# A streamed first attention pass, folded batch norms, and a cast on GpSimd, in a stack of four graph layers

## What was changed

A step of the first pass is now a block and a pair of heads: two tiles, in one of three pairs of buffers (the third is the buffer that held x transposed). The tiles are moving operands, as in the second pass; the row sums come from extra products with 32 columns of ones, four of them in four quarters of the output partitions. Only the first half of x transposed and the first head are needed ahead of the first tile; the remaining node products and f1 rows are computed between the steps ("fill"). The first pair's row sums and its normalisation, the degree sums and the product of two later weights are placed inside the second half of the pass. The adjacency blocks are rounded to bf16 by GpSimd. The encoder's batch norms are no longer applied to the data: the first scales the encoder's weights and its bias, the second the head weights behind the second pass. Half of the elu behind the second pass is placed ahead of its end; the self loops move into the wait of the last batch norm.

```diff
             for t in range(NB):
+                pool.wait_ge(adj_in[t % 2], 16 * (t // 2 + 1))
+                pool.tensor_copy(adj_t[:, t, :], adj_row[:, t % 2, :]).then_inc(adj_cast, 1)
...
-                    v.wait_ge(adj_in[k // 2], 16 * m + 16)
-                    v.tensor_copy(row, adj_row[:, k // 2:k // 2 + 1, :]).then_inc(adj_cast, 1)
...
+        tiles = [[att[:, 0, :], att[:, 1, :]], [att[:, 2, :], att[:, 3, :]], [early[:, 0, :], early[:, 1, :]]]
...
+            def tanh(t, h2):
...
+                if t >= SLOTS:
+                    act.wait_ge(att_done, t - SLOTS + 1)
+                    if h2:
+                        act.wait_ge(spilled[t % SLOTS], 16 * (t // SLOTS))
+                h = 2 * pair + h2
+                act.activation(tiles[t % SLOTS][h2], f1[:, h, :], ACT.Tanh, scale=0.5,
+                               bias=f2_half[:, j, h:h + 1]).then_inc(tanh_done, 1)
...
+            for t in range(STEPS):
+                for h2 in range(2):
+                    tanh(t, h2)
+                for h2 in range(2):
+                    exp(t, h2)
...
+            for t in range(STEPS):
+                if t < NB:
+                    v.wait_ge(adj_cast, t + 1)
+                mask(t, 0)
+                if t == NB:
+                    take_raw()
+                mask(t, 1)
+                if 1 <= t <= 10:
+                    keep_fill(2 * t + 2)
+                    keep_fill(2 * t + 3)
...
+            def attend(t):
...
+                for g in range(2):
+                    pe.wait_ge(mask_done, 4 * t + 3 + g)
+                    for n in (2 * g, 2 * g + 1):
+                        for h2 in range(2):
+                            h = 2 * pair + h2
+                            pe.matmul(ps[h2 * D:(h2 + 1) * D, n, :], yh[:, j, h * D:(h + 1) * D],
+                                      tiles[t % SLOTS][h2][:, n * CH:(n + 1) * CH], start=j == 0, stop=j == NB - 1,
+                                      skip_group_check=True)
+                    for q in range(4):
+                        n, h2 = 2 * g + q // 2, q % 2
+                        mm = pe.matmul(ps[32 * q:32 * q + 32, 4 + 2 * pair + g, :], ones_f[:],
+                                       tiles[t % SLOTS][h2][:, n * CH:(n + 1) * CH], start=j == 0, stop=j == NB - 1,
+                                       skip_group_check=True)
+                mm.then_inc(att_done, 1)
...
+            for t in range(STEPS):
+                attend(t)
+                if t < 10:
+                    fill(2 * t + 4)
+                    fill(2 * t + 5)
...
+            power = bn_variance(bn_measure(xc, 2 * NC - 1, heads_first=True))
+            step(bn_affine(power, G_ENC, B_ENC, bn_a, bn_b))
+            for c in range(FB):
+                v.tensor_scalar(w_enc[:, c, :], w_all[:, W_ENC, c, :], bn_a[:, c:c + 1], None, ALU.mult).then_inc(enc_scaled, 1)
+            v.wait_ge(shift_full, 1)
+            v.tensor_tensor(enc_bias[:], par[:, BIAS_ENC, :], ps[:, 7, 0:FB], ALU.subtract).then_inc(enc_bias_ready, 1)
+            mask_even(1)
+            power = bn_variance(encode_join())
...
-            batchnorm(feat_1, G_ENC, B_ENC, last)
-            mask_even(0)
...
-            last = elu_join("enc", feat_2, feat_1, measure=True)
-            batchnorm(feat_2, G_ENC2, B_ENC2, last)
...
+            feature_product("enc", w_enc, xc, first=enc_ready)
+            for i in range(NC - 1):
+                pe.wait_ge(elu_done, FB * (i + 1))
+                for k in (2 * i, 2 * i + 1):
+                    pe.wait_ge(kept["enc"], k + 1)
+                    to_nodes(k)
+            combine(0)
+            pe.wait_ge(elu_done, 8)
+            for k in (6, 7):
+                pe.wait_ge(kept["enc"], k + 1)
+                to_nodes(k)
...
+            elu_join("yw", yT, None, heads_first=True, chunks=range(NC), early_tmp=True)
             take_pair(1)
-            self_loops(ALU.add)
-            elu_join("yw", feat_2, None, heads_first=True)
-            last = elu_join("dec", feat_1, feat_2, measure=True)
-            batchnorm(feat_1, G_DEC, B_DEC, last)
+            elu_join("yw", yT, None, heads_first=True, chunks=range(NC, 2 * NC))
+            last = elu_join("dec", feat_1, yT, measure=True)
+            batchnorm(feat_1, G_DEC, B_DEC, last, meanwhile=lambda: self_loops(ALU.add))
```

More of the change, by code:

```diff
@@ L236, in chunk_bank @@
             return FB * ((i + 2) % NC)
[L238 to L243, removed]
         STEPS = 2 * NB
+        FILLS = 24
+        PASS = 2 * STEPS
+        MASKS = 4 * STEPS
+        EMB_MEASURED = 2 * NG + 2
+        SPILLS = [len(range(k, STEPS, SLOTS)) for k in range(SLOTS)]
         block = ctx.enter_context(nc.Block())
@@ L263, in _ @@
[L263 to L274, removed]
@@ L371, in attention @@
[L371 to L407, removed]
@@ new lines, in tanh @@
+            def tanh(t, h2):
+                pair, j = divmod(t, NB)
+                if t == 0 and h2 == 0:
+                    act.wait_ge(kept["f1"], NC)
+                elif t == 0:
+                    act.wait_ge(f1_kept, NC)
+                elif j == 0:
+                    act.wait_ge(fill_kept, 16 + NC * (h2 + 1))
+                if j % 2 == 0 and h2 == 0:
+                    act.wait_ge(f2_kept, 8 * pair + j // 2 + 1)
+                if t >= SLOTS:
[5 more added lines that the diff above has]
+                               bias=f2_half[:, j, h:h + 1]).then_inc(tanh_done, 1)
@@ L409, in even_tanh, with exp @@
+            def exp(t, h2):
+                act.wait_ge(tanh_done, 2 * t + h2 + 1)
+                tile = tiles[t % SLOTS][h2]
+                act.activation(tile, tile, ACT.Exp, scale=0.5).then_inc(exp_done, 1)
             def even_tanh(u):
                 pair, j = divmod(u, NB)
-                if u >= 4:
+                if u < 2:
+                    act.wait_ge(att_done, STEPS - 2)
+                    act.wait_ge(spilled[2], 16 * SPILLS[2])
+                elif u == 2:
+                    act.wait_ge(elu_done, 8)
+                elif u == 3:
+                    act.wait_ge(full["emb"], 8)
+                    act.wait_ge(var_ready, EMB_MEASURED)
+                else:
@@ L420, in even_exp, with elu_parts @@
                 act.activation(even_tile(u), even_tile(u), ACT.Exp, scale=0.5).then_inc(exp_done, 1)
[L422 to L429, removed]
             elu_n = 0
-            def elu_parts(st, bias):
+            def elu_parts(st, biases, chunks=range(8), early_tmp=False):
                 nonlocal elu_n
-                for k in range(8):
-                    b = par[:, bias, k % FB:k % FB + 1] if bias is not None else 0.0
+                for k in chunks:
+                    b = biases(k)
                     act.wait_ge(full[st], k + 1)
@@ new lines, in _ @@
+            act.activation(qk_add[:], ps[:, 5, F:F + 5], ACT.Copy).then_inc(kept["m"], 1)
+            even_tanh(0)
+            even_exp(0)
+            act.wait_ge(sums_turned, 1)
+            act.wait_ge(att_done, STEPS)
+            for g in range(2):
+                act.activation(row_tmp[g], ps[:, 6 + g, :], ACT.Copy).then_inc(sums_kept[1], 1)
+            keep_rinv()
+            even_tanh(1)
+            even_exp(1)
+            act.wait_ge(enc_bias_ready, 1)
+            for k in range(7):
+                encode_parts(k)
@@ L585, in mask_tile, with keep_fill @@
-            def mask_tile(pair, m, k):
-                g0 = PAIR * pair
-                row = adj_t[:, bass.ds(2 * m + k // 2, 1), :]
-                if g0 == 0 and k % 2 == 0:
-                    v.wait_ge(adj_in[k // 2], 16 * m + 16)
-                    v.tensor_copy(row, adj_row[:, k // 2:k // 2 + 1, :]).then_inc(adj_cast, 1)
-                    v.wait_ge(adj_cast, 2 * m + (k // 2 + 1))
-                v.wait_ge(exp_done, 4 * m + (g0 + k + 1))
-                tile = att_tile(k)
+            def keep_fill(k):
+                v.wait_ge(fill_full, k + 1)
+                if k < 16:
+                    c, p = divmod(k, NB // 2)
+                    src = ps[:, fill_bank(k), 0:2 * (P + 2)].rearrange("p (b e) -> p b e", b=2)
+                    v.tensor_scalar(f2_half[:, 2 * p:2 * p + 2, 2 * c:2 * c + 2], src[:, :, P:P + 2], 0.5, None,
+                                    ALU.mult).then_inc(f2_kept, 1)
+                    ins = v.tensor_copy(yh[:, 2 * p:2 * p + 2, c * P:(c + 1) * P], src[:, :, 0:P])
+                else:
+                    h, i = divmod(k - 16, NC)
+                    ins = v.tensor_copy(f1[:, 2 + h, i * CH:(i + 1) * CH], ps[:, fill_bank(k), :])
+                ins.then_inc(fill_kept, 1)
@@ L595, in mask_tile, with mask, take_raw @@
+            def mask(t, h2):
+                v.wait_ge(exp_done, 2 * t + h2 + 1)
+                tile = tiles[t % SLOTS][h2]
                 for o in (0, N // 2):
-                    v.tensor_tensor(tile[:, :, o:o + N // 2], tile[:, :, o:o + N // 2], row[:, :, o:o + N // 2],
```

(155 more changed lines are left out.)

490 lines of the change are left out of this document (215 added, 275 removed).

## The computation

```python
Xw = jnp.einsum('hnd,hde->hne', Xh, W)              # 4 heads of 64 features
f1 = jnp.einsum('hnd,hd->hn', Xw, V[:, 0, :, 0])
f2 = jnp.einsum('hnd,hd->hn', Xw, V[:, 1, :, 0])
sig = jax.nn.sigmoid(f1[:, :, None] + f2[:, None, :])
local_att = _masked_softmax(local_pattern[None] * sig, lmask)
...
Xa = jnp.einsum('hij,hjd->hid', att, Xw)
Xn = _batchnorm(Xc, enc_bn_gamma, enc_bn_beta)
emb = _mlp_block(Xn, enc_mlp_W, enc_mlp_b, enc_mlp_bn_gamma, enc_mlp_bn_beta)   # batchnorm(elu(x W^T + b) + x)
Y = jnp.einsum('hij,hjd->hid', att, Yh)             # Yh: emb by heads
Y = jnp.einsum('hnd,hed->hne', Y, W)
Yc = jax.nn.elu(Yc)
out = _mlp_block(Yc, dec_mlp_W, dec_mlp_b, dec_mlp_bn_gamma, dec_mlp_bn_beta)
...
x = _layernorm(x + _L0_gnn_ref(x, adj, adj, ...), axis=-1)
```

## Where the time went without the edit

| stretch, by the chain of waits | us |
|---|---|
| first products of the first pass begin | 28.5 |
| first pass done, last head taken | 269.6 |
| products of the second pass begin | 314.0 |
| ScalarE's last tile of the second pass done | 423.4 |
| second pass done | 431.8 |
| layer 0's last batch norm applied | 465.4 |
| end | 902.4 |

### Profiler output for the unedited kernel

One profiled execution on the slowest core, in us unless ns is written; L12 is line 12 of the kernel. 1 busy time (PEld: TensorE's weight loads), 2 busy tenths in 40 slices (PEclk: granted clock), 3 DMA queues, 4 the chain that ended last, 5 costly groups with the idle time before them and its releaser, 6 DMA issues.

```text
span 902.4 us, 12778 instructions
## 1 busy us (share of the span) xinstructions
PE 872.2 (97%) x4984; PEld 680.6 (75%) x4990; DVE 597.1 (66%) x942; ACT 521.9 (58%) x415; POOL 72.6 (8%) x105
## 2 busy tenths in 40 slices
PE   8999999999999999999999999989999999989995
PEld 5799999999995733322357886778888888878884
DVE  2887778666669856676795445486878688765233
ACT  4889999999996679998539432010111101135530
POOL 1011122111100031000011000000000000000000
PEclk9999999999999999999999999999999999999998
DMA  5477775433332178876100000000000000000001
GB/s 209 164 283 288 285 285 209 165 139 139 139 145 89 74 253 287 305 288 233 52 1 0 1 1 1 0 1 1 1 1 0 1 1 1 1 0 1 24 24 46
DMA packets 17798, 93.35 MB, mean 103 GB/s; under 512 B 1888, under 2 KB 7008, under 8 KB 7136
## 3 DMA queue, kind: packets, MB, share of 16 engines
q1 hardware_dynamic: 16784, 90.58, 26.8%
q10 hardware_dynamic: 976, 2.24, 0.7%
HBM read 57.16 MB, written 35.65 MB: 103 GB/s over the span
## 4 chain that ended last, share of the span: by engine, by line
issue 47%; PE 37%; ACT 10%; DVE 4%; DMA 1%; POOL 0%; SPq 0%; POOLq 0%; DVEq 0%
PE ps L1055 25%; PE ps L1089 3%; ACT big L414 3%; ACT x_now L420 2%; ACT x_now L414 2%; ACT big L420 2%; PE ps L952 2%; PE ps L1008 2%; PE ps L1034 2%; DMA x_now<-in_xT 1%; DVE big L686 1%; PE ps L1017 1%; PE ps L973 1%; PE ps L984 1%; DVE bn_st L653 0%
## 5 line engine op out<-in xcount | busy, mean ns | idle before, releaser
L1055 PEld LDWEIGHTS ps<-mov_s,big 128*128 128x128 f32 x2048 | 231.0, 192 | 5.6 <-DVE big L596 3.1
L1055 PE MATMUL ps<-mov_s,big 128*128 128x96 f32 x2048 | 234.0, 276 | 0.2 <-DVE big L596 0.2
L596 DVE TENSOR_TENSOR big<-big,adj_t 128x1024 f32<-128x1024 f32 x128 | 149.5, 1227 | 58.8 <-ACT big L393 58.0
L545 ACT ACTIVATE f_all<-f_all 128x1024 f32<-128x1024 f32 x32 | 33.8, 1057 | 207.6 <-DVE f_all L892 205.8
L388 ACT ACTIVATE big<-f_all,f_half 128x2048 f32<-128x2048 f32 x64 | 124.8, 1993 | 7.2 <-PE ps L1055 6.6
L393 ACT ACTIVATE big<-big 128x2048 f32<-128x2048 f32 x64 | 118.4, 1899 | 0.0
L1290 PE MATMUL ps<-node_a,f_all 128*128 128x257 f32 x512 | 115.5, 383 | 2.5 <-ACT f_all L545 2.5
L1263 PE MATMUL ps<-big 128*128 128x256 f32 x512 | 111.8, 379 | 0.0
L1290 PEld LDWEIGHTS ps<-node_a,f_all 128*128 128x128 f32 x512 | 97.5, 192 | 17.1 <-issue 2.7
L1263 PEld LDWEIGHTS ps<-big 128*128 128x128 f32 x512 | 96.7, 190 | 12.9
L504 ACT ACTIVATE wide<-adj_t 128x1024 fp32r<-128x1024 bf16 x64 | 65.7, 1074 | 44.2 <-PE ps L1189 35.2
(11 more groups left out here) (162 smaller groups left out, 1024.3 us busy)
## 6 DMA issues: line engine op xcount, KB each, us to landing
odd_heads<-big SPq DMA_DIRECT2D x32, 1024.0 KB, 3.9
node_a<-in_adjT SPq DMA_DIRECT2D x16, 1024.0 KB, 6.0
f_all<-odd_heads SPq DMA_DIRECT2D x16, 1024.0 KB, 4.8
big<-odd_heads SPq DMA_DIRECT2D x16, 1024.0 KB, 4.8
x_now<-in_xT SPq DMA_DIRECT2D x2, 1024.0 KB, 7.8
x_now<-in_x SPq DMA_DIRECT2D x1, 2048.0 KB, 9.5
out<-x_now SPq DMA_DIRECT2D x4, 512.0 KB, 2.9
w_all<-in_weights ACTq DMA_DIRECT2D x1, 1792.0 KB, 8.2
```

What stands on the lines that cost most here:

```text
L596: v.tensor_tensor(tile[:, :, o:o + N // 2], tile[:, :, o:o + N // 2], row[:, :, o:o + N // 2], ALU.mult).then_inc(mask_done, 1)
L1055: mm = pe.matmul(ps[:, HEAD_BANKS * (k % 2) + b // PER_BANK, o:o + MOVING], att_tile(k)[:, :, b * P:(b + 1) * P], mov_s[:, k, :], start=Fa ...
```

## Expected

ScalarE's tanh and exp were taken to bound the first attention pass, so about 240 us stay. Gains of 13, 11 and 4 us, in sum 28, less 3 for new waits, gave 881 us, 8 times in 10 within 864 to 904.

## Timing with the edit

The kernel now needs 1.2% less time.

The changed kernel takes 894.88 us (893.50 to 896.11, four runs) against 905.90 us (four runs) of the kernel before: a ratio of 0.9877, 95% interval 0.9857 to 0.9898. It is 11 us faster, where 25 were forecast. The profiled execution took 893.74 us, with a span of 892.0 us.

A forecast was written before the change was run, and what follows sets the result against it.

The forecast's parts named there:

- 13 us off at the start of the first pass: Start of first pass: f1 and 16 node products leave ScalarE's way; 13 us off, pass ends near 256 us, not 269.6.
- 11 us off between the passes: Between the passes: transposes, two batch norm applications and the first pair's share go; 11 us gained.
- 4 behind: Behind the second pass: half of the first elu and the self loops are hidden, about 4 us.
- gave back 3: Whole kernel: 3 us of the 28 us gained are given back for new waits.
- The first pass stays at ScalarE's rate: First attention pass: ScalarE is the limit and all 64 tiles are kept, so about 240 us stay.
- TensorE keeps under ScalarE: First pass: products and row sums take 5.4 to 7.1 us a step, under ScalarE's 7.6 us or so for two tiles.
- The encoder product, 13.7 us, stays: Between the passes: the encoder product keeps its 13.73 us.
- ScalarE reaches its second-pass tiles 32 us after the pass: Between the passes: ScalarE should reach its second-pass tiles 32 us after the first pass, not 50.
- the loss by the two tiles more: Second pass: ScalarE has 30 tiles to make where 28 were left, 2 x 3.7 us back.
- The way to slower: First pass: GpSimd's casts and VectorE's masks double each other's time, some 60 us, about 940 us; slower by over 0.2%: 0.11.

## Review

### Why the prediction was right in direction and wrong in size

**What made the kernel 11 us faster.** ScalarE's tiles set the pace of both attention passes, and the change takes other work out from between them. By the traces 2.3 us come from the end of the first pass, 4.6 us from the stretch between the passes and 3.7 us from behind the second one. The largest single term lies between the passes: from the end of the encoder product until ScalarE goes on with its tiles 23.1 us became 4.7. Two things left that stretch. One is the second batch norm: with it alone applied to the data again the kernel took 901.2 us, 6.4 us more. The other is TensorE's work that the chain before had there, 10.7 us of degree and weight products and 3.6 us of rows of reciprocals, which the change moves into the first pass; that this gives most of the rest is read from the chain, for no run put it back. The third pair of tile buffers is what lets the new first pass run at ScalarE's rate at all: with two pairs, and all else of the change, the kernel took 915.1 us, 20 us more and slower than before the change.

**What took the missing 14 us.** The forecast took 13 us off at the start of the first pass, nothing back at its end, 11 us off between the passes and 4 behind, and gave back 3. Against this 5 us are missing at the start of the pass, 5.7 at its end, 6.4 between the passes and 0.3 behind, 17.4 us, of which the 3 given back cover a part. The first 5 were never there to be gained. The rest lies mostly with TensorE, in two ways. The products moved into the pass kept the pass's end nearly where it was: without most of them the kernel took 888.2 us, 6.7 us less. And behind the waits that the change leaves TensorE its clock was halved, in the first step of the second pair of heads, in the rows of reciprocals and bias products behind the pass, and in the encoder product. With products of zeros in those waits the kernel took 887.5 us, the median of four executions: two took 883.3 and 883.4, two 891.5 and 892.2 at a lower mean clock, so that remedy is not a sure one. The trace of the fastest shows 7.5 us won from these three places, and 2.1 us from a first tile that happened to begin earlier. The two ways overlap in the first step of the second pair of heads, 2.6 us, so they don't simply add up.

Point by point:

- *The first pass stays at ScalarE's rate, so about 240 us.* Right: ScalarE's first tile to its last exp took 238.5 us, with the same 1.99 and 1.90 us a tile.
- *13 us come off at the start, so the pass ends near 256 us instead of 269.6.* Wrong, and the largest miss: it ended at 267.3 us. The first half of this step was mis-sized: ScalarE's last exp came 8 us earlier (253.8 for 261.8), not 13. The 13 us stood for the f1 products and the 16 node products (6.87 and 6.72 us) being in ScalarE's way, but ScalarE's first tile had begun at 15.9 us before as well, ahead of all 16 node products (18.7 to 25.4 us), and begins at 15.3 us now. What was gained are waits and copies between the first tiles, 7.4 us. The second half failed in kind: the prediction let TensorE end with ScalarE.
- *TensorE keeps under ScalarE, 5.4 to 7.1 us of products a step against 7.6.* The attention products and row sums alone took 5.74 us, within the estimate, and this held for the first pair of heads. For the second it failed, because the prediction counted only these. The change also puts the degree products (8 x 1.83 us), the weight products (4.06 us), the transposes of the first pair's row sums (1.88 us) and its rows of reciprocals (3.80 us) into the pass's second half, 24.4 us over 16 steps. TensorE came out of the first step of that half 12.6 us behind ScalarE, for VectorE copied the first pair's features between that step's masks (2.4 us) and the clock was halved (2.6 us). With degree products a step takes 7.57 us against ScalarE's 7.39, so it never caught up, and ended 13.5 us behind the last exp. With degree and weight products mostly left out it ended 7.7 us behind, which is what the last masks and the last step need.
- *The encoder product, 13.7 us, stays.* Wrong: it took 16.5 us. TensorE had waited 5.3 us for VectorE's statistics ahead of it, the granted clock was 0.50 from 280 to nearly 289 us, and the kernel before had filled that wait with degree products, now in the pass, and kept 1.00. With products of zeros in the wait it took 13.84 us. That moving work out of the stretch between two passes also takes away what kept the clock up was missing from the sum. The Trainium skill, "TensorE: Matmul & The Clock Gate" (Part 1: The HAM clock gate), says that a gate passes half of the clock's pulses when TensorE has not been busy; the trace agrees, 0.50 behind each of the waits that end at 147 and 282 us.
- *ScalarE reaches its second-pass tiles 32 us after the pass, 11 us gained between the passes.* It took 37.6 us, with 4.6 us gained; before it had been 47.9 us, where the prediction reckoned with 50. The mechanism was right (18.4 us less from the encoder product's end), and the loss by the two tiles more was seen (5.6 us, 7.4 forecast); the 2.8 us of the encoder product and 5.5 us ahead of it were not. Of these 5.5 us the halved clock made 2.2, by the run with products of zeros. The chain also has new work there, the second pair's row sums copied out and turned (267.3 to 270.5 us) and 1.9 us of bias products; no run takes these out, so the remaining 3.3 us stay open.
- *Half of the elu and the self loops hidden, 4 us.* Right: 3.7 us.
- *The way to slower: GpSimd's casts and VectorE's masks double each other.* It didn't come: the masks took 1.25 us each from 20 to 140 us where they had taken 1.23. A cast takes 1.9 us, and in the trace most casts fall where VectorE waits for ScalarE. With the cast on VectorE again the kernel took 892.8 us, the same within the spread: this part of the change is neutral.

### What to carry to other kernels

When work is moved from between two passes into a pass that another engine bounds, add up *all* that now stands in each engine's queue for a step, not the main products alone: 24 us over 16 steps were enough to keep TensorE from winning back a lag that it had from one slow step. Ask too what the moved work did where it was: here the products in a wait had kept TensorE's clock up, and without them the next long product ran its first third at half clock (16.5 for 13.7 us). The number of buffers is worth testing by itself: the way from tanh to the products' end was a little longer than two steps, so with two pairs the kernel took 20 us more than with three.

### What the runs showed of the hardware

GpSimd rounds 128x2048 from fp32 to bf16 in 1.90 us, VectorE in 1.22. Where a cast falls among the masks, the masks slow down, and the cast a little. With two pairs of buffers, the timeline of VectorE and of GpSimd:

```profile
42.18 6.33 DVE L597 TENSOR_TENSOR big<-big,adj_t 128x1024 f32<-128x1024 f32 x4 [4.30 <-ACT big L395]
...
49.56 4.63 DVE L597 TENSOR_TENSOR big<-big,adj_t 128x1024 f32<-128x1024 f32 x4 [0.26 <-ACT big L395]
...
44.10 2.19 POOL L344 CAST adj_t<-node_a 128x2048 bf16<-128x2048 f32 x1 [5.84 <-DMA node_a<-in_adjT]
```

Four masks take 4.63 us alone and 6.33 us around a cast, 1.7 us more: nearly the whole cast is added to the masks, while the cast took 2.19 us for 1.90. The Trainium skill, "GPSIMD Engine Reference" (Key points), says that GpSimd shares its SBUF interfaces with VectorE and contends with instructions of two SBUF inputs, which the masks are; the trace agrees, and gives the 1.7 us.

Eight instructions of 64 columns took 1.87 us and eight of 32 columns 1.00 us at full clock, 512 moving columns each, 0.23 and 0.13 us an instruction, where the encoder product's instructions of 128 columns took 13.73 / 32 = 0.43 us: 1.8 and 3.4 times the rate, so two, and three to four, ran side by side.

The clock fell to 0.50 also while TensorE was busy all the time: at 255 us of the changed kernel, behind 20 instructions of one moving column each, the next step's products took 2.80 and 1.70 us for 1.87 and 1.00.

```profile
253.00:255.00 2.00, 2.00 (x16) 0.97 0.00 0
255.00:257.00 2.00, 2.00 (x10) 0.50 0.00 0
```

In the kernel before, the clock was 0.50 from 306 to 308 us, behind the same 20 instructions. With two pairs of buffers it stayed at 1.00 behind them (272 to 282 us), so these instructions alone don't decide it; what does stays open.
